# A graph, attention and expert layer on one core: edge counts and final norm without GpSimd

**Trace summary.** How to read it: one execution, slowest core, us unless ns; L and a number is a source line. 1 busy time by engine, 2 the same in 40 slices (tenths; PEclk the granted TensorE clock), 3 DMA queues, 4 the chain that set the end, 5 groups by cost and what they waited for, 6 DMA issues and landing times.

```text
span 2125.1 us, 28320 instructions
## 1 busy us (share of the span) xinstructions
PE 1943.3 (91%) x10975; PEld 1835.3 (86%) x10975; DVE 1180.7 (56%) x2061; ACT 594.3 (28%) x1176; POOL 559.8 (26%) x399
## 2 busy tenths in 40 slices
PE   6689979699978899999899999999979999999994
PEld 4367768699968799978899999999979999999994
DVE  7889424688858543377662442442467344274256
ACT  1342202688857431122430110100151001011021
POOL 3332520111100063221331330431206133043045
PEclk9899979799979999999999999999999999999997
DMA  3231220111022331001310210110023011021012
GB/s 123 99 112 69 84 61 1 57 40 59 32 86 94 110 117 45 1 23 60 124 51 23 60 53 8 60 38 23 24 75 102 9 52 60 9 74 45 16 50 111
DMA packets 74476, 124.32 MB, mean 59 GB/s; under 512 B 3297, under 2 KB 45065, under 8 KB 74348
## 3 DMA queue, kind: packets, MB, share of 16 engines
q1 hardware_dynamic: 74348, 122.59, 17.8%
HBM read 97.12 MB, written 25.45 MB: 58 GB/s over the span
## 4 chain that ended last, share of the span: by engine, by line
PE 76%; DVE 9%; DMA 5%; ACT 4%; issue 4%; POOL 1%; DVEq 1%; SPq 0%; ACTq 0%; POOLq 0%
PE pb L965 23%; PE pa L604 22%; PE pb L604 11%; PE pa L657 4%; PE pb L756 3%; PE pb L873 2%; PE pa L743 2%; PE pa L756 2%; DMA md<-md_d 2%; DMA wt_d<-xu 1%; PE pb L774 1%; DVE S1h L1609 1%; DMA xg<-xg_d 1%; ACT sm L1331 1%; DVE st L1871 1%
## 5 line engine op out<-in xcount | busy, mean ns | idle before, releaser
L965 PE MATMUL pb<-X_hi,uw_hi 128*128 128x416 f32 (+1 forms) x864 | 305.4, 353 | 6.1 <-issue 6.1
L965 PE MATMUL pb<-X_hi,uw_lo 128*128 128x416 f32 (+1 forms) x864 | 305.0, 353 | 0.0
L965 PE MATMUL pb<-X_lo,uw_hi 128*128 128x416 f32 (+1 forms) x864 | 304.9, 353 | 0.0
L1524 ACT ACTIVATE tr<-pb,V 128x418 f32<-128x418 f32 (+1 forms) x144 | 87.7, 610 | 768.1 <-PE pb L965 768.0
L604 PE MATMUL pa<-dw_hi,hh 128*125 128x384 f32 x960 | 246.4, 338 | 0.7 <-ACT tr L1524 0.7
L604 PE MATMUL pa<-dw_hi,hl 128*125 128x384 f32 x960 | 245.9, 337 | 0.0
L604 PE MATMUL pa<-dw_lo,hh 128*125 128x384 f32 x960 | 245.9, 337 | 0.0
L1925 DVE CAST hh<-tr 128x418 fp32r<-128x418 f32 (+1 forms) x144 | 115.4, 801 | 220.8 <-ACT tr L1524 220.8
L1083 POOL CAST uw_hi<-raw 128x768 fp32r<-128x768 f32 x48 | 42.9, 895 | 700.7 <-PE pb L965 610.0
L604 PEld LDWEIGHTS pa<-dw_hi,hh 128*125 128x125 f32 x960 | 172.4, 185 | 1.1 <-ACT tr L1524 1.0
L604 PEld LDWEIGHTS pa<-dw_lo,hh 128*125 128x125 f32 x960 | 172.9, 185 | 0.0
(11 more groups left out here) (353 smaller groups left out, 3704.5 us busy)
## 6 DMA issues: line engine op xcount, KB each, us to landing
raw<-in_L_mix_fc_w SPq DMA_DIRECT2D x48, 384.0 KB, 3.3
raw<-in_L_ffn_w SPq DMA_DIRECT2D x48, 384.0 KB, 3.2
md<-md_d SPq DMA_DIRECT2D x20, 610.4 KB
md_d<-mds SPq DMA_DIRECT2D x10, 610.4 KB
raw<-in_L_mix_qkv_w SPq DMA_DIRECT2D x24, 192.0 KB, 5.0
TOK<-in_x SPq DMA_DIRECT2D x10, 375.0 KB
xn_d<-TOK SPq DMA_DIRECT2D x10, 375.0 KB
xu<-in_x SPq DMA_DIRECT2D x10, 375.0 KB
```

What stands on the lines that cost most here:

```text
L965: last = nc.tensor.matmul(pb[:, j % 4, 0:n], w_[:, kk, :], x_[:, kk, o:o + n], start=(kk == 0 and q == 0), stop=(kk == KT - 1 and q == 2))
L1524: last = A_(RE[f"tr{j % 3}"][:, 0:w], pb[:, j % 4, 0:w], ACT.Identity if func == "mish" else func, bias=bias(b))
```

**Timings so far.**

- median of 3 runs: 2130.74 us
- profiled execution, own time: 2126.85 us
- its span: 2125.1 us
- TensorE matmul busy: 1943.3 us (91%)
- VectorE busy: 1180.7 us (56%)
- ScalarE busy: 594.3 us (28%)
- GpSimd busy: 559.8 us (26%), 399 instructions
- VectorE busy in 0 to 110 us: 90.57 us
- TensorE busy in 228 to 296 us: 46.86 us
- TensorE busy in 2056 to 2111 us: 42.12 us

**Computes.**

```python
xn = _layernorm(x)
# graph branch: every pair (dst, src) is counted, attention weights use counts as a mask and a log factor
x_norm = layer_norm(xn, norm_g, norm_b)
out1 = gat_conv(x_norm, src, dst, W1, ...)        # (x_norm @ W1), softmax over incoming edges
out2 = gat_conv(out1, src, dst, W2, ...)
graph = concatenate([xn, out2]) @ Wu + bu
x = x + graph + mix(xn)
# ffn branch: experts, residual, last norm
y = einsum('be,beld->bld', gate, out) + x_in
mu = y.mean(-1); var = ((y - mu) ** 2).mean(-1)
x = x + (y - mu) * rsqrt(var + 1e-5) * ln_g + ln_b
```

**Change tried.** In the edge stage the tables (mds), X_lo, the low parts of the Wu and W1 pages and the sum of bu move from GpSimd to VectorE, and the high parts and bbc to ScalarE. The gain of W1 is applied in the split itself, so that the raw page is left as it is. SyncE asks for W1 pages 3 and 4 after the rows of tile 5 and page 5 after those of tile 6. At the end, ScalarE takes mean and spread of tiles 0 to 7, VectorE those of 8 and 9, and VectorE makes both sums with X2 that GpSimd made.

```diff
-                sp.wait_ge(*at("e_md", t + 1))
-                sp.dma_start(md_d[t], RM[f"mds{t % 2}"][:]).then_inc(sem(f"md_out{t % 2}"), 16)
                 if t == 0:
                     for k in range(3, KT):
                         rows_page(PG_WU + k, A["gnn_Wu"][0:D, :], k)
+                sp.wait_ge(*at("e_md", t + 1))
+                sp.dma_start(md_d[t], RM[f"mds{t % 2}"][:]).then_inc(sem(f"md_out{t % 2}"), 16)
                 if t == XFIRST + 1:
                     for k in range(3):
                         rows_page(PG_W1 + k, A["gnn_W1"], k)
...
 
             for u in range(NT - XFIRST - 2, NT):
                 graph_tile(u)
-                if u >= NT - 3:
-                    k = u - (NT - 3) + 3
+                for k in {NT - 5: (3, 4), NT - 4: (5,)}.get(u, ()):
+                    sp.wait_ge(*at("c0_mm", k - 2))
                     rows_page(PG_W1 + k, A["gnn_W1"], k)
 
+            sp.wait_ge(*at("c0_mm", KT))
...
             for t in range(NT):
                 sp.dma_start(RX["X2"][:, t, :], x2_d[t]).then_inc(sem(f"X2_in{t}"), 16)
             for t in range(NT):
-                if t < NT - 1:
-                    sp.wait_ge(*at("f_o", t + 1))
-                else:
-                    sp.wait_ge(*at("f_last", 1))
+                sp.wait_ge(*at("f_o", t + 1))
                 sp.dma_start(out_t[t], TK[:, t, :]).then_inc(sem("f_out"), 16)
             sp.wait_ge(*at("f_out", 16 * NT))
...
-            for k in range(3):
-                split_page(PG_WU + k, wu[k])
-            pool.wait_ge(*at("bu_in", 32))
-            g_.tensor_tensor(RE["bu"][:], RE["bu"][:], RE["xu1"][:], ALU.add).then_inc(sem("bu_ok"), 1)
-            pool.wait_ge(*at("v_cp", 1))
-            for k in range(KT):
-                last = g_.tensor_scalar(RE["bbc"][:, k, :], ones[:], vcol("gnn_norm_b", k), None, ALU.mult)
-            last.then_inc(sem("bbc"), 1)
-
-
-            def x_low(u):
-                pool.wait_ge(*at("x_ev", u + 1))
-                g_.tensor_tensor(X_lo[:, :, columns(u)], RE["fx"][:], X_hi[:, :, columns(u)].bitcast(fp32), ALU.subtract
-                                 ).then_inc(sem("x_lo"), 1)
-
-            for t in range(NT):
-                t0 = RM[f"t0_{t % 2}"]
-                mds = RM[f"mds{t % 2}"]
-                for u in x_tiles(t):
-                    x_low(u)
-                pool.wait_ge(*at("e_ln", t + 1))
-                g_.tensor_tensor(mds[:], mds[:], t0[:, 0:N], ALU.subtract).then_inc(sem("e_md"), 1)
-                if 1 <= t < 4:
-                    split_page(PG_WU + t + 2, wu[t + 2])
-
-
-            for s in range(2):
-                pool.wait_ge(*at(f"md_out{s}", 16 * NT // 2))
-            for k in range(KT):
-                if k < XFIRST:
-                    x_low(NT - XFIRST + k)
-                i = PG_W1 + k
-                src = raw[i % NRAW]
-                pool.wait_ge(*at("c0_mm", k + 1))
-                ch.link(g_.tensor_scalar(src[:], src[:], vcol("gnn_norm_g", k), None, ALU.mult))
-                split_page(i, w1[k])
...
-            pool.wait_ge(*at("gb_in", 32))
-            X2, bt = RX["X2"], RW["b2r1"]
-            for t in range(NT):
-                pool.wait_ge(*at(f"X2_in{t}", 16))
-                g_.tensor_tensor(X2[:, t, :], X2[:, t, :], bt[:], ALU.add).then_inc(sem("f_x2"), 1)
-            for t in range(NT - 1):
-                pool.wait_ge(*at("f_x2", t + 1))
-                pool.wait_ge(*at("f_m", t + 1))
-                g_.tensor_tensor(TK[:, t, :], TK[:, t, :], X2[:, t, :], ALU.add).then_inc(sem("f_o"), 1)
...
+            def page_high(i, hi, **kw):
+                act.wait_ge(*at(f"bw_in{i % NRAW}", page_landed(i)))
+                A_(hi[:], raw[i % NRAW][:], **kw).then_inc(sem("bw_hi"), 1)
+
+            act.wait_ge(*at("cst", 2))
+            act.wait_ge(*at("v_cp", 1))
+            act.wait_ge(*at("zsel_ok", 1))
+            for k in range(KT):
+                last = A_(RE["bbc"][:, k, :], ones[:], ACT.Copy, scale=vcol("gnn_norm_b", k))
+            last.then_inc(sem("bbc"), 1)
+            for k in range(3):
+                page_high(PG_WU + k, wu[k][0], func=ACT.Copy)
             for t in range(NT):
                 tiles = ln_tiles(t - 1)
                 if tiles:
...
                     act.wait_ge(*at("ln_rs", t - 1))
                     for u in tiles:
                         A_(TOK[:, u, :], TOK[:, u, :], ACT.Identity, scale=rs[:, 0, u:u + 1], bias=nm[:, u:u + 1]).then_inc(sem("ln_xn"), 1)
-            for u in range(NT - XFIRST, NT):
-                x_out(u)
+                if t == 1:
+                    for k in range(3, KT):
+                        page_high(PG_WU + k, wu[k][0], func=ACT.Copy)
+
+
+            x_out(NT - 3)
+            for k in range(KT):
+                if k == 2:
+                    x_out(NT - 2)
+                    for s in range(2):
+                        act.wait_ge(*at(f"md_out{s}", 16 * NT // 2))
+                if k == 3:
+                    x_out(NT - 1)
+                page_high(PG_W1 + k, w1[k][0], func=ACT.Copy, scale=vcol("gnn_norm_g", k))
 
             act.wait_ge(*at("c0_mm", KT))
...
                     q_parts(r + QRING)
 
-            def root(tag, t, name):
-
-                act.wait_ge(*at(f"{tag}_ag", t + 1))
+            def root(tag, t, name, first=0):
+
+                act.wait_ge(*at(f"{tag}_ag", t + 1 - first))
                 A_(ve[:, 3, t:t + 1], mv[:, t, 1:2], ACT.Sqrt, bias=eps[name]).then_inc(sem(f"{tag}_sd"), 1)
 
             def normal(tag, t, out_, in_):
...
                         ups(ACT.Silu)
                     with act.Else():
                         ups(ACT.Gelu)
+            def spread_of(t):
+
+                act.wait_ge(*at("dn_acc", NT * (ALL_GROUPS - 1) + t + 1))
+                A_(RE["x2s0"][:], TK[:, t, :], ACT.Copy, accum_out=st[:, t, 0, 0:1]).then_inc(sem("f_sum"), 1)
+                act.wait_ge(*at("f_sum", t + 1))
+                A_(mv[:, t, 0:1], st[:, t, 0, 0:1], ACT.Copy, scale=-1.0 / D).then_inc(sem("f_mean"), 1)
+                act.wait_ge(*at("f_mean", t + 1))
+                A_(RE["x2s1"][:], TK[:, t, :], ACT.Square, bias=mv[:, t, 0:1], accum_out=st[:, t, 0, 1:2]).then_inc(sem("f_sq"), 1)
+                act.wait_ge(*at("f_sq", t + 1))
+                A_(ve[:, 3, t:t + 1], st[:, t, 0, 1:2], ACT.Sqrt, scale=1.0 / D, bias=eps["eps5"]).then_inc(sem("f_sd"), 1)
+
             for t in range(NT):
-                root("f", t, "eps5")
-                normal("f", t, TK[:, t, :], TK[:, t, :])
+                if t < FACT:
+                    spread_of(t)
+                else:
+                    root("f", t, "eps5", FACT)
+                if t >= 1:
+                    normal("f", t - 1, TK[:, t - 1, :], TK[:, t - 1, :])
+            normal("f", NT - 1, TK[:, NT - 1, :], TK[:, NT - 1, :])
 
         @block.vector
         def _(dve):
...
                 dve.wait_ge(*at("wt_mm", u + 1))
                 v.tensor_tensor(w2(xu[:]), graph_slot(u), w2(xu[:]), ALU.add).then_inc(sem("wt_ev"), 1)
 
+            def edge_table(t):
+
+                mds = RM[f"mds{t % 2}"]
+                dve.wait_ge(*at("e_ln", t + 1))
+                v.tensor_tensor(mds[:], mds[:], RM[f"t0_{t % 2}"][:, 0:N], ALU.subtract).then_inc(sem("e_md"), 1)
+
+            def x_low(u):
+
+                dve.wait_ge(*at("x_ev", u + 1))
+                v.tensor_tensor(X_lo[:, :, columns(u)], RE["fx"][:], X_hi[:, :, columns(u)].bitcast(fp32), ALU.subtract
+                                ).then_inc(sem("x_lo"), 1)
+
+            def page_low(i, pair, gain=1.0):
+
+                dve.wait_ge(*at("bw_hi", i + 1))
+                v.scalar_tensor_tensor(out=pair[1][:], in0=raw[i % NRAW][:], scalar=gain, in1=pair[0][:].bitcast(fp32),
+                                       op0=ALU.mult, op1=ALU.subtract).then_inc(sem("bw_split"), 1)
+
             dve.wait_ge(*at("bnd", 1))
             dve.wait_ge(*at("e_ec", 1))
             dve.wait_ge(*at("c_const", 4))
             for t in range(NT):
                 one_hots(t)
+                for u in x_tiles(t - 1):
+                    x_low(u)
                 if ln_tiles(t - 1):
                     token_norms(t - 1)
+                for k in {0: (0, 1, 2), 2: (3, 4, 5)}.get(t, ()):
+                    page_low(PG_WU + k, wu[k])
                 if ln_tiles(t):
                     dve.wait_ge(*at(f"x_in{t - 1}", 16 * len(ln_tiles(t))))
                     token_moments(t)
...
                 if t == 5:
                     dve.wait_ge(*at("ln_sd", 4))
                     v.reciprocal(rs[:, 1:3, :], ve[:, 2:4, :]).then_inc(sem("ln_r"), 1)
+                if t == 2:
+                    dve.wait_ge(*at("bu_in", 32))
+                    v.tensor_tensor(RE["bu"][:], RE["bu"][:], RE["xu1"][:], ALU.add).then_inc(sem("bu_ok"), 1)
+                    dve.wait_ge(*at("bu_ok", 1))
                 if t >= XFIRST + 2:
                     graph_rows(t - XFIRST - 2)
```

(81 more changed lines are left out.)

**After the run.** The edit saved 1.9% of the run time.

The changed kernel takes 2090.68 us (median; 2087.36 to 2092.74) against 2129.94 us in the same comparison (2128.63 to 2131.43). The ratio is 0.9812, 95% interval 0.98 to 0.9823: 39 us less.

What follows compares the result with a forecast made beforehand. TensorE was taken to limit most of the span, with the change acting elsewhere: VectorE's compares before 110 us, stores and page loads from 236 to 292, and the last 60 us. 2130.7 - 10 - 22 - 9 = 2090 us, range 2078 to 2106.

Steps and rivals of the forecast that it cites:

- VectorE was held while GpSimd worked: Start of the edge stage, before 110 us: VectorE's one-hot compares run longer while GpSimd works; net 10 us gained.
- The count of held small compares: Start: D1h compares average 0.405 us against about 0.25 with GpSimd silent; 31 us over 200, about 22 before 110 us.
- the work taken over: Start: VectorE takes six page low parts (1 us each), four tables (1.4 us each) and the bu sum, 12 us.
- Tiles 5 to 9 lie in TensorE's shadow: From 128 to 228 us TensorE bounds (20 us a tile) and VectorE's 4 us more per tile fit in: 0.
- Early page requests shorten the tail: Edge stage tail: W1 pages 3 to 5 requested after tiles 5 and 6; first W1 product 22 us earlier than 295.6.
- The forecast delay of the rows of tile 5: Edge stage tail: the rows of tile 5 come some 6 us later, behind the splits.
- Stores leave as tiles are ready: Last stage: last add stays near 2110 us, but output stores no longer wait for one bunch of GpSimd adds; 9 us gained.
- The way to the slower side: Edge stage: 35 us moved to VectorE is exposed, late graph rows starve TensorE; ends near 2140 us; slower: chance 0.02.

**Why the total was right and its terms were not.**

The forecast was 2090 us, made of 10 us at the start, 22 us in the tail of the edge stage and 9 us at the end; 2090.68 us was measured. The mechanisms of the first two held. All the sizes were off, and their errors cancel: the traces give 16.4, 17.5 and 5.9 us, less 0.2 us between. That the total came out within 1 us is luck.

- **Main cause.** The edge stage brought 34 of the 39 us: with the last stage alone put back as it was, the kernel took 2095.55 us. In it two things count: VectorE is no longer held while GpSimd works (most of the 20.2 us gained up to the fifth count table, by VectorE's busy time), and three weight pages are asked for earlier (24.1 us in the tail, of which 17.5 us were left after what the rest of the change cost there).
- **VectorE was held while GpSimd worked (right, undersized).** Up to the fifth count table 20.2 us were gained, forecast net 10. About 12 us of GpSimd subtractions that nobody waits for, put into the changed kernel, made VectorE busy 6.6 us longer up to that table and the kernel 7.8 us slower. The count of held small compares was right: I took 22 us of them, and the 100 of this stretch fell from 46.1 to 25.2 us. So was the work taken over, 12 us forecast and 12.9 measured. The step that failed is what the sum left out: the large compares (57.7 to 54.2 us) and VectorE's idle time (20.8 to 15.1 us), which was named but given no share. In all, VectorE's busy time in the stretch fell by 14.5 us (106.3 to 91.8), though it had more to do. How much of the 20.2 us is the lock alone stays open. TensorE's matmuls were also busy 7.1 us less in the stretch, at a granted clock of 0.92 and not 0.85, and three pages of Wu were asked for ahead of the first table's store; neither effect was measured by itself.
- **Tiles 5 to 9 lie in TensorE's shadow (wrong).** The forecast put the five later tables at 0, since TensorE would set their pace; measured was a loss of 3.8 us: five intervals of 20.2 us became 21.0 us. In the changed kernel the chain of waits runs, in each of these rounds, from the last one-hot over X_lo (0.85 us) and two graph-row sums (0.88 and 0.97 us) to the next product of TensorE. I had weighed VectorE's added time per tile against its idle time (4 us, where a table and X_lo take 1.44 and 0.93), not asked what stands between its last one-hot and the product that waits for it. That X_lo's place causes the loss is argued from the chain and not shown: with X_lo moved ahead of the one-hots the intervals stayed at 20.9 us, other waits appeared, and the kernel took 2097.12 us.
- **Early page requests shorten the tail (right, with a forecast 22 us for 17.5).** With the request of W1 pages 3 to 5 put back behind the rows of tiles 7 to 9, and VectorE's work on these pages behind all rows, the kernel took 2113.72 us, and the stretch from the last table to the first scores 95.3 us instead of 71.1. The forecast delay of the rows of tile 5, about 6 us, was there: they were ready 15.0 us behind the table instead of 8.2. But of the 32 us of transfers that the forecast named in the chain, only the two page loads (14.5 us) left it. The row stores stayed, and with them the chain (12.50, 10.16, 9.07 and 5.85 us) passes the delay on and became the new limit. I had also counted the splits' move off GpSimd as a gain; with late requests none showed.
- **Stores leave as tiles are ready (they did, but it was worth less).** Forecast 9 us, measured 5.9: the last add came 52.8 us behind the stage's start (54.7 before), and the end 10.25 us behind it (14.2 before), where the forecast left about 5. With the stores of tiles 0 to 6 cut to a quarter the queue was near empty, and the end still came 9.9 us behind the last add. The term that was mis-sized is what remains at the end: the last three tiles become ready within 4.7 us, and three stores follow one another.
- **The way to the slower side (did not come about as a whole).** It needed VectorE to be slow for a reason other than GpSimd. The compares that shorten once GpSimd is silent, and the run with idle subtractions, speak against that. The late graph rows that it named are the part that came: 3.8 us over tiles 5 to 9, and the delay in the tail.

**What to carry to other kernels.**

- Before work is moved from GpSimd to VectorE, add up what it costs VectorE already where VectorE sets the pace: look for VectorE instructions that are several times their usual length and end with a GpSimd instruction. Work taken over can then cost less than work left next door.
- A load that is issued in order behind stores inherits their waits. Asking for three weight pages two or three tiles earlier was worth 24 us in its stretch here, but each edit of such an order must be read for circular waits: work that waits for a page must not stand in front of what releases the next page's request. With pages 3 to 5 asked for late and VectorE's work on each standing in front of the next tile's rows, three page loads of 6.49, 6.87 and 6.88 us stood one behind the other in the chain of waits.
- Slack of an engine over a round is not enough to call added work free; follow the path from its last product in the round to whoever waits for it.

**What the runs showed of the hardware.**

Token tiles of 125 rows move at about 128 GB/s, also with several of them queued, and weight pages of 128 rows of the same length far faster. Transfers of the changed kernel, 2024 to 2040 us (X2 tiles only), 40 slices:

```profile
DMA  1225333333333333333323333333333333333323
GB/s 8 77 115 164 138 131 131 131 123 138 131 131 131 123 138 131 123 131 131 138 115 131 131 123 123 123 131 123 123 131 131 123 123 131 123 123 131 131 115 131
DMA packets 668, 1.99 MB, mean 124 GB/s; under 512 B 25, under 2 KB 25, under 8 KB 667
...
q1 hardware_dynamic: 667, 1.97, 31.4%
```

and 1994 to 2000 us (two weight pages):

```profile
DMA  0000000000039913699993100000000593394999
GB/s 0 0 0 0 0 0 0 0 0 0 0 102 184 102 41 143 266 410 389 430 369 144 41 0 0 0 0 0 0 0 0 82 205 41 61 184 143 369 369 389
```

The busy share stands at 3 tenths (31.4% of 16 engines on the queue, its last number above) with 125 rows and reaches 9 tenths and 430 GB/s with 128. The Trainium skill, page "DMA: Bandwidth & Descriptors", section "Why a DMA increments its semaphore by 16 and not by 1", says that a transfer uses the largest number of engines up to 16 that divides the slowest dimension of both its sides; for 125 rows that is 5, and 5 of 16 is 31%, so the trace agrees. No run here cut the tiles in another way, so what that would bring to the row stores of the edge stage and to the last three output stores was not measured.

With eight GpSimd adds of two SBUF operands running in the last stage, VectorE's sum with one operand in PSUM and its moments kept their length (1.00 and 1.02 us for 125 x 768), while its product of two SBUF operands did not (2.18 us against 0.95). In the edge stage the 16-bit compares with one tensor operand in SBUF were held as well (2.90 us against 0.24).
